# Magnitudes by ScalarE and one product instead of two in 6 of 16 groups of a maximum search

**Profiler page.** The page is one execution under the profiler, slowest core; times in us unless marked ns, Lnnn a source line. Parts: engine busy times, 40 slices in busy tenths (PEclk is TensorE's granted clock), DMA queues, the critical chain, the costliest instruction groups (busy, mean ns, idle before and its releaser), DMA issues. The chain is left out here.

```text
span 1831.1 us, 51868 instructions
## 1 busy us (share of the span) xinstructions
PE 1580.2 (86%) x20148; PEld 1223.0 (67%) x20148; DVE 1607.5 (88%) x2767; ACT 1194.9 (65%) x2041; POOL 917.6 (50%) x891
## 2 busy tenths in 40 slices
PE   0179999999999999999999999985899999686899
PEld 0157888888888888888888888863344344332788
DVE  5658999999999999999999999974699699799887
ACT  0046778787777777777777777764565699543332
POOL 5025877787787777878778777874000000000000
PEclk9789999999999999999999999986899999898899
DMA  3034443434344343444444434321347537462465
GB/s 100 12 98 114 128 123 109 133 113 122 109 128 127 106 134 116 118 118 122 131 111 128 122 110 121 103 84 51 142 177 302 214 135 265 180 219 79 166 228 180
DMA packets 226025, 246.20 MB, mean 134 GB/s; under 512 B 51696, under 2 KB 184064, under 8 KB 225792
## 3 DMA queue, kind: packets, MB, share of 16 engines
q1 hardware_dynamic: 225792, 243.02, 42.0%
HBM read 137.11 MB, written 99.35 MB: 129 GB/s over the span
## 5 line engine op out<-in xcount | busy, mean ns | idle before, releaser
L1012 POOL TENSOR_TENSOR self_p_lo<-self_p,self_p_hi 128x512 f16<-128x512 f32 x256 | 297.1, 1161 | 112.0 <-ACT self_p L738 111.8
L998 POOL TENSOR_TENSOR cross_u<-cross_y,cross_mx 128x480 f32<-128x480 f32 x256 | 252.9, 988 | 136.0 <-DVE cross_mx L865 135.0
L1012 POOL TENSOR_TENSOR cross_p_lo<-cross_p,cross_p_hi 120x512 f16<-120x512 f32 x256 | 297.1, 1161 | 6.0 <-ACT cross_p L738 6.0
L1135 PE MATMUL banks<-x_hl,w_gu_t 128*128 128x512 f16 x528 | 204.1, 387 | 46.2 <-PEq L1197 15.3
L1065 POOL PARTITION_ALL_REDUCE stats<-stats x5 | 1.8, 357 | 416.3 <-DVE stats L1058 403.1
L736 ACT ACTIVATE self_p_hi<-banks 128x512 f16<-128x512 f32 x256 | 152.3, 595 | 84.6 <-PE banks L606 84.5
L1136 PE MATMUL banks<-x_hl,w_gu_t 128*128 128x512 f16 x528 | 204.4, 387 | 0.0
L1137 PE MATMUL banks<-x_hl,w_gu_t 128*128 128x512 f16 x528 | 204.0, 386 | 0.0
L736 ACT ACTIVATE cross_p_hi<-banks,shift 120x512 f16<-120x512 f32 x256 | 179.2, 700 | 15.2 <-PE banks L606 14.7
L851 DVE SCALAR_TENSOR_TENSOR self_u<-banks,self_mx 128x512 f32<-128x512 f32 x256 | 177.0, 691 | 8.8
L846 DVE TENSOR_REDUCE self_mx<-banks 128x4 f32<-128x512 f32 x256 | 174.3, 681 | 10.1 <-PE banks L572 9.5
(11 more groups left out here) (212 smaller groups left out, 5239.3 us busy)
## 6 DMA issues: line engine op xcount, KB each, us to landing
q_stack<-q_scratch SPq DMA_DIRECT2D x192, 128.0 KB, 2.7
q_scratch<-q_t SPq DMA_DIRECT2D x64, 256.0 KB, 2.7
x_scratch<-x SPq DMA_DIRECT2D x64, 256.0 KB, 2.1
x_hl<-x_parts_scratch SPq DMA_DIRECT2D x28, 512.0 KB, 5.0
k_blk<-k_scratch SPq DMA_DIRECT2D x192, 64.0 KB, 2.7
raw_gate_scratch<-stage SPq DMA_DIRECT2D x16, 768.0 KB, 3.3
slot_in<-raw_gate_scratch SPq DMA_DIRECT2D x16, 768.0 KB, 4.2
up_scratch<-f_up SPq DMA_DIRECT2D x12, 768.0 KB, 4.1
```

The source lines that it names most:

```text
L998: pool.tensor_tensor(C.u[:, r, :].rearrange("p (h n) -> p h n", h=HU), C.y[:, r, :].rearrange("p (h n) -> p h n", h=HU), C.mx[:, r, :].uns ...
L1012: pool.tensor_tensor(att_.p_lo[0:n, kk % 4, :], att_.p32[0:n, kk % 2, :], att_.p_hi[0:n, kk % 4, :], ALU.subtract).then_inc(att_.s_lo, 1)
L1135: pe.matmul(bank, w_gu_t[:, k, 0, cols], hi, start=k == 0, stop=False)
```

**Starting point.**

| | before |
|---|---|
| time, median of 3 runs | 1829.22 us (1828.81 to 1834.48) |
| the profiled execution: its own time, its span | 1832.92 us, 1831.1 us |
| busy over the span: PE, DVE, ACT, POOL | 86%, 88%, 65%, 50% |
| the maximum stage, 1581 to 1694 us: DVE, PE, ACT busy | 107.50, 88.59, 47.62 us |

**Task.**

```python
def act_qdq(x):
    qmax = 2.0 ** (ACT_BITS - 1) - 1.0
    scale = jnp.maximum(jnp.max(jnp.abs(x)) / qmax, 1e-12)
    return jnp.clip(jnp.round(x / scale), -qmax - 1.0, qmax) * scale
...
up = act_qdq(x @ lpbq_dequant(w_up).T)
gate = act_qdq(x @ lpbq_dequant(w_gate).T)
sig = fixed_qdq_u16(jax.nn.sigmoid(gate))
gate = act_qdq(gate * sig)
o = act_qdq(gate * up)
return o @ lpbq_dequant(w_down).T
```

**Modification.** In the groups at positions 2, 4, 7, 10, 12 and 14, all of them recomputed ones, ScalarE also writes |gate| (128 x 3072, from the kept product) and |up| (three times 128 x 1024, out of the same banks as the rounding), each into a single buffer, and signals a pair of banks as read after both passes. VectorE makes one pass over the magnitudes there, and two passes in the other ten groups. All of VectorE's passes now write one output buffer and each waits for the one before; before there were three buffers, and a pass waited for the one three before it.

```diff
--- before.py
+++ after.py
@@ -1088,6 +1088,7 @@
         REDONE = [g for g in F_ORDER if g >= SPILLED]
         KEPT_U = F_ORDER[-4:]
         D_ORDER = KEPT_U + F_ORDER[:-4]
+        MAGNITUDES = [2, 4, 7, 10, 12, 14]
 
 
         def pair_of(q, c):
@@ -1482,10 +1483,17 @@
 
         with ExitStack() as c2:
             ring = sb("f_up16", [P, 2, W2], I16, c2)
-            o_all = sb("f_o", [P, 3, W2], U8, c2)
-            o_max = sb("f_o_max", [P, 2, NG], F32, c2)
+            u_abs = sb("f_up_magnitude", [P, W2], I16, c2)
+            g_abs = sb("f_gate_magnitude", [P, W2], I16, c2)
+            o_all = sb("f_o", [P, W2], U8, c2)
+            o_max = sb("f_o_max", [P, 2 * NG - len(MAGNITUDES)], F32, c2)
             s_omax = sem("f_o_maximum_ready")
+            s_gabs = sem("f_gate_magnitude_ready")
             s_ust = [sem(f"f_up16_stored_{n}") for n in range(2)]
+
+            def maxima(n):
+
+                return sum(1 if a in MAGNITUDES else 2 for a in range(n))
 
             def f_u16(n):
                 g = F_ORDER[n]
@@ -1523,7 +1531,7 @@
                     loads = 0
                     for n, g in enumerate(F_ORDER):
                         if n >= 2 and g not in KEPT_U:
-                            act.wait_ge(s_omax, 2 * (n - 1))
+                            act.wait_ge(s_omax, maxima(n - 1))
                             act.wait_ge(s_ust[n % 2], 16 * (n // 2))
                         if g < SPILLED:
                             loads += 1
@@ -1533,10 +1541,18 @@
                                                scale=st(C_U)).then_inc(s_u16, 1)
                         else:
                             q = 2 * NG + REDONE.index(g)
+                            if n in MAGNITUDES:
+                                k = MAGNITUDES.index(n)
+                                if k:
+                                    act.wait_ge(s_omax, maxima(MAGNITUDES[k - 1] + 1))
+                                act.activation(g_abs[:, :], keep[:, g * W2:(g + 1) * W2], ACT.Abs).then_inc(s_gabs, 1)
                             for c in range(3):
+                                cols = slice(c * PAIR, (c + 1) * PAIR)
                                 act.wait_ge(s_raw, 3 * q + c + 1)
-                                act.activation(f_u16(n)[:, c * PAIR:(c + 1) * PAIR], pair_bank(3 * q + c), ACT.Copy,
-                                               scale=st(C_U)).then_inc(s_u16, 1)
+                                last = act.activation(f_u16(n)[:, cols], pair_bank(3 * q + c), ACT.Copy, scale=st(C_U))
+                                if n in MAGNITUDES:
+                                    last = act.activation(u_abs[:, cols], pair_bank(3 * q + c), ACT.Abs, scale=st(C_U))
+                                last.then_inc(s_u16, 1)
 
                 @block.gpsimd
                 def _(pool):
@@ -1546,17 +1562,20 @@
                 def _(dve):
                     for n, g in enumerate(F_ORDER):
                         dve.wait_ge(s_u16, u16_steps(n, 1 if g < SPILLED else 2))
-                        for way in range(2):
-                            k = 2 * n + way
-                            if k >= 3:
-                                dve.wait_ge(s_omax, k - 2)
-                            dve.tensor_tensor_reduce(out=o_all[:, k % 3, :], in0=keep[:, g * W2:(g + 1) * W2],
-                                                     in1=f_u16(n), scale=(1.0, -1.0)[way], scalar=0.0,
-                                                     op0=ALU.mult, op1=ALU.max,
-                                                     accum_out=o_max[:, way, n:n + 1]).then_inc(s_omax, 1)
-                    dve.wait_ge(s_omax, 2 * NG)
+                        if n in MAGNITUDES:
+                            dve.wait_ge(s_gabs, MAGNITUDES.index(n) + 1)
+                        for way in range(1 if n in MAGNITUDES else 2):
+                            in0, in1 = (g_abs[:, :], u_abs[:, :]) if n in MAGNITUDES \
+                                else (keep[:, g * W2:(g + 1) * W2], f_u16(n))
+                            k = maxima(n) + way
+                            if k:
+                                dve.wait_ge(s_omax, k)
+                            dve.tensor_tensor_reduce(out=o_all[:, :], in0=in0, in1=in1, scale=(1.0, -1.0)[way],
+                                                     scalar=0.0, op0=ALU.mult, op1=ALU.max,
+                                                     accum_out=o_max[:, k:k + 1]).then_inc(s_omax, 1)
+                    dve.wait_ge(s_omax, maxima(NG))
                     main.step(dve, dve.tensor_tensor(st(REAL), st(S_P), st(S_U), ALU.mult))
-                    main.global_max(dve, o_max[:, :, :].rearrange("p a n -> p (a n)"))
+                    main.global_max(dve, o_max[:, :])
                     main.quant_scale(dve, S_O, C_O)
                     main.step(dve, dve.tensor_scalar(st(S_O), st(S_O), 1.0 / WS, None, ALU.mult))
 
```

**Predicted.** VectorE was taken to bound the maximum stage; 19.7 us saved, less 3.1 us of waits, was outweighed by ScalarE's delays and late loads. The stage ends 6 us later, handovers add perhaps 1 us: 1836 us, range 1828 to 1842 us.

**Outcome.** Change in run time: +0.39%.

The changed kernel takes 1838.51 us (median of 15 runs, 1834.09 to 1841.22); the kernel before, timed beside it, 1829.98 us. The ratio taken over all these runs is 1.0039, with a 95% interval of 1.0027 to 1.0051, so the change costs 7.1 us (4.9 to 9.3). The two medians alone lie 8.5 us apart; the text goes by the ratio, which has an interval.

A forecast was written before the change was run, and what follows sets the result against it.

The forecast's parts named there:

- VectorE bounds the stage, and six passes are 19.7 us: Maximum stage: VectorE's 32 passes of 3.29 us each fill it but for 3.7 us; six go, 19.7 us.
- The new waits cost 0.12 us a pass: VectorE's passes in the maximum stage: waiting for the last one adds 0.12 us each, 3.1 us over 26 passes.
- ScalarE needs 9.0 us in a changed group, and VectorE gives it 6.6 us; so VectorE runs dry for 2 to 3 us: Changed groups following a wait: ScalarE takes 9.0 us, released 6.6 us before the need; VectorE idles 2 to 3 us.
- The load is issued only behind ScalarE's work, so the loaded groups come late: Loaded groups: VectorE starts position 5 at 1621.6 instead of 1616.5 us; position 9 is 8 us late as well.
- TensorE stalls on the banks: Maximum stage: ScalarE's extra passes hold the banks longer, so TensorE stalls; no size of its own given.
- The stage gets 6 us longer, with perhaps 1 us of handovers more: Maximum stage: ends near 1696.5 instead of 1690.45 us, 6 us later; small handovers left out add perhaps 1 us.
- The other side: ScalarE keeps ahead, about 1813 us: Maximum stage: extra work fits ScalarE's idle time, VectorE saves 19.7 - 3.1 us; faster by over 0.3% had chance 0.12.

**Why the prediction was right.**

The prediction was a slower kernel, 1836 us, and the kernel took 1838.51 us beside 1829.98 us before; by the ratio of the runs it is 7.1 us slower. **The main cause of the slowdown is that ScalarE's work for the magnitudes lies on the path between two passes of VectorE.** With the changed waits and with one pass in the six groups but no magnitudes written, the maximum stage took 99.27 us; with the magnitudes, 113.16 us. That is 13.9 us of cost. The shorter VectorE work brought 11.2 us (110.45 to 99.27 us), and the waits that each pass makes for the one before cost 1.6 to 4.1 us (from 108.86 or 106.31 us to 110.45 us). The sum is +4.2 to +6.9 us, and the timed difference 7.1 us.

The second cause is the loads of the stored groups, which are issued only behind ScalarE's work. With them issued three positions earlier the stage of the changed kernel took 102.79 us, less than that of the kernel before. So neither cause would have made the stage longer without the other.

| maximum stage | us |
|---|---|
| kernel before, two traces | 108.86, 106.31 |
| with the new waits alone | 110.45 |
| and one pass in six groups, no magnitudes | 99.27 |
| and the magnitudes: the changed kernel, two traces | 113.16, 113.03 |
| the changed kernel with the absolute gate value ahead of the ring wait | 107.25 |
| the changed kernel with the loads three positions earlier | 102.79 |

Point by point:

- *VectorE bounds the stage, and six passes are 19.7 us.* Right as a price of the passes, but it could not be had whole: with the magnitudes left out, only 11.2 us came. A faster VectorE runs into the loaded groups, whose loads are issued no earlier, with gaps of 6.34 and 2.22 us.
- *The new waits cost 0.12 us a pass.* Right within a group. From one group to the next, where the engine waits for ScalarE's data too, it was 0.23 us. With its mix of passes the changed kernel has 10 of the one and 15 of the other, which makes up to 4.7 us instead of the 3.1 us forecast.
- *ScalarE needs 9.0 us in a changed group, and VectorE gives it 6.6 us; so VectorE runs dry for 2 to 3 us.* Right in size: 8.8 us against two passes of together 6.8 us, and gaps of 1.91 to 2.01 us in front of all six magnitude passes. But the forecast tied them to a wait for the ring buffer, and only positions 2 and 7 have that wait. At 4, 10 and 12 ScalarE came straight from the group before, with no lead over VectorE, and at 14 it waited for the single magnitude buffer. With |gate| moved ahead of the wait for the ring buffer, the gaps at positions 2 and 7 went, the other four stayed, and the stage fell to 107.25 us.
- *The load is issued only behind ScalarE's work, so the loaded groups come late.* Right. ScalarE finished position 4 28.6 us into the stage (forecast 28.4 us, before 23.3 us). VectorE started position 5 at 38.55 us, against 34.92 us before and a forecast of 40.0 us, because the load landed 6.2 us after its issue and not 7.9 us, as it had before. Position 9 came 5.5 us later than before, where 8 us was forecast; 1.5 us of that difference come from position 5, and for the rest the forecast shows no steps. With the loads issued three positions earlier both gaps vanished, and the stage fell to 102.79 us. The gaps in front of the loaded groups are mostly not the magnitudes' doing: without the magnitudes they were 6.34 and 2.22 us, with them 6.55 and 3.92 us.
- *TensorE stalls on the banks.* It does, for 13.4 us instead of 6.2 us, but this reached VectorE only in gaps of 0.86 and 1.46 us at positions 3 and 11.
- *The stage gets 6 us longer, with perhaps 1 us of handovers more.* In the first pair of traces it was 4.3 us: the forecast had position 9 start 2.5 us too late and made up 0.8 us of that behind it. With the repeat of the kernel before it is up to 6.9 us, since that first trace had loads that landed late. That the total forecast, +7 us, lies so close to the 7.1 us measured is therefore partly luck: the forecast was stepped from the trace with the late loads, against which the stage grew by 4.3 us only.
- *The other side: ScalarE keeps ahead, about 1813 us.* It had idle time enough in sum (81 of 117 us busy around the stage after the change), but not between VectorE's release and its next need. Even with no magnitudes to write, the stage came down to 99.27 us only, and the ratio to the kernel before was 0.9985 (1829.00 beside 1833.33 us, by medians).

What stays open: the kernel with one pass and no magnitudes was timed 2.7 us below the kernel before (interval 6.0 us below to 0.4 us above), though its maximum stage was shorter by 7.0 to 9.6 us; and the changed kernel with |gate| ahead of the ring wait was timed 3.3 us above it (0.0 to 6.8 us), though its stage of 107.25 us lies between the two of the kernel before. So what lies outside the stage took some us more in these runs than in those of the kernel before, or the traced executions aren't typical. In the trace of the kernel without magnitudes the attention stage ended at 1288.29 us, against 1286.40 and 1288.10 us in the two of the kernel before, and over all traces from 1283.67 to 1293.76 us. Whether that scatter is chance or goes with the program isn't settled. The share of the stage in the 7.1 us rests on four traces, and each step between the kernels in the table on one trace of each edited kernel.

**What to carry to other kernels.**

Idle time of a helper engine is worth something only if it lies between the moment at which its input or buffer comes free and the moment at which its result is needed; a share of busy time doesn't show that, and the release and the next need in the timeline do. Work that needs no freshly released buffer belongs ahead of the wait for it (that alone gave 5.9 of 113 us here). When the bounding engine gets faster, look next at transfers whose issue hangs on a third engine: they take up the gain (here about 9 of 20 us) unless they are issued earlier (which gave 10.4 us here).

**What the runs showed of the hardware.**

- Two passes of VectorE with no wait on each other overlapped: each lasted 3.35 us, and they started 3.28 us apart. With one output buffer and a wait for the one before they started 3.40 us apart, and 3.51 us where a wait for ScalarE's data stood ahead of it. The Trainium skill ("VectorE: DVE Perf Modes", section "The DRAIN you can't avoid") says of eight copies in a row that the semaphore after each "costs nothing extra". For these passes the trace differs: the wait cost 0.12 and 0.23 us, and the measurement decides.
- ScalarE alternated between its copy and its absolute value in the changed groups with starts 1.0 us apart, as it does among copies: the change of function cost nothing that the trace shows. The Trainium skill ("ScalarE: Activation LUTs", section "Table sets: the hidden batching unit") has both functions in every table set, which agrees.
- The same load, two DMAs of 768 KB of which the first half is timed here, landed 7.9 us after its issue in one execution of the kernel before and 7.0 us in another, and the next such load after 7.2 and 6.1 us. VectorE's gaps were 3.7 us in the first and 1.2 us in the second, and the maximum stage of the kernel before took 108.86 and 106.31 us.
